# A vision tower on one core: an early stage with other transfers, preparations on other engines, and TensorE work in its gaps

## The edit

The transfers go out in another order: the embedding weights in three pieces between the chunks of the input, and the small constants ahead of the weights of queries and keys. The embedding weights are split by ScalarE (high) and VectorE (rest) in four groups instead of by GpSimd in six. GpSimd fills all the zeros, adds the biases to the position rows, and makes the rests of the query, key and value weights; their high parts and the small preparations of constants go to ScalarE, which also makes one of the three repeats. The keys are read by VectorE from the bank, with bias and mask in one operation, and `all_keys` is gone. TensorE gets four zero matmuls between the embedding and the queries and keys, the value products run one pair further ahead, and the product that puts in the mask uses 128 rows instead of 74. Semaphores are renamed to fit.

```diff
@@ -282,9 +283,9 @@
             return 7 if 3 <= u < FT and u % 2 else 3
 
 
+        WE_GROUPS = ((0, 1), (1, 2), (2, 4), (4, CHUNKS))
         WARM_UP = 9
-        POSITIONS = 16
-        PREP = 21
+        FILL_UP = 4
 
 
...
@@ -303,13 +304,14 @@
 
         @block.sync
         def _(sp):
-            sp.dma_start(we_raw[:, 0, :], w_emb[:, 0, :]).then_inc(we_first_in, 16)
             for c in range(CHUNKS):
+                if c == 3:
+                    sp.dma_start(we_raw[:, 2:, :], w_emb[:, 2:, :]).then_inc(we_in[2], 16)
+                if c < 2:
+                    sp.dma_start(we_raw[:, c, :], w_emb[:, c, :]).then_inc(we_in[c], 16)
                 sp.dma_start(x_raw[:, c, :], x_t[:, c, :]).then_inc(x_in[c], 16)
-                if c == 0:
-                    sp.dma_start(we_raw[:, 1:, :], w_emb[:, 1:, :]).then_inc(we_in, 16)
+            sp.dma_start(sm[:], small).then_inc(small_in, 16)
             sp.dma_start(wqk_raw[:], w_qk).then_inc(wqk_in, 16)
-            sp.dma_start(sm[:], small).then_inc(small_in, 16)
             sp.dma_start(wv_raw[:], w_v).then_inc(wv_in, 16)
             sp.dma_start(sel_raw[:], sel).then_inc(sel_in, 16)
...
@@ -337,48 +339,46 @@
         @block.gpsimd
         def _(pool):
             pool.memset(wqk_hi[:].bitcast(F32), 0.0).then_inc(pool_zero, 1)
-
-            for c in range(CHUNKS):
-                if c == 1:
-                    pool.memset(sel_sb[:].bitcast(F32), 0.0).then_inc(sel_zero, 1)
-                pool.wait_ge(we_first_in if c == 0 else we_in, 16)
-                pool.tensor_scalar(we_sb[:, c, 0:D], we_raw[:, c, :], 1.0, 1.0, ALU.mult, ALU.mult)\
-                    .then_inc(we_hi_done, 1)
-                pool.wait_ge(we_hi_done, c + 1)
-                pool.tensor_tensor(we_sb[:, c, 2 * P:3 * P], we_raw[:, c, 0:P], we_sb[:, c, 0:P].bitcast(F32),
-                                   ALU.subtract).then_inc(we_lo_done, 1)
-                pool.tensor_tensor(we_sb[:, c, D:2 * P], we_raw[:, c, P:D], we_sb[:, c, P:D].bitcast(F32),
-                                   ALU.subtract).then_inc(we_lo_done, 1)
-
-            pool.wait_ge(wqk_in, 16)
-            pool.wait_ge(pool_zero, 1)
-            pool.wait_ge(zero_fill, 1)
+            pool.memset(wqk_lo[:].bitcast(F32), 0.0).then_inc(pool_zero, 1)
+            pool.memset(queries[:], 0.0).then_inc(query_zero, 1)
+            pool.memset(values[:, :, :, :, VH * HD:VW], 0.0).then_inc(value_zero, 1)
+            pool.memset(ctx_t[:, :, TOKENS:PADDED], 0.0).then_inc(pool_zero, 1)
+            pool.memset(sel_sb[:].bitcast(F32), 0.0).then_inc(sel_zero, 1)
+
+            pool.wait_ge(small_in, 16)
+            for part, rows in (("a", P), ("b", DB)):
+                pos, bias, cls = (col(f"{n}_{part}", rows) for n in ("pos", "bemb", "cls"))
+                pool.tensor_scalar(pos[:, 1:SEQ], pos[:, 1:SEQ], bias, 1.0, ALU.add, ALU.mult)\
+                    .then_inc(positions_done, 1)
+                pool.tensor_scalar(pos[:, 0:1], pos[:, 0:1], cls, 1.0, ALU.add, ALU.mult).then_inc(positions_done, 1)
+            pool.wait_ge(pool_zero, 2)
             for r in range(2):
-                for w in range(2):
-                    dst = wqk_hi[:, w, r, :, DB:2 * DB]
-                    src = wqk_raw[:, w, r, :].rearrange("p (g c) -> p g c", g=QG)
-                    pool.tensor_scalar(dst, src, 1.0, 1.0, ALU.mult, ALU.mult).then_inc(wqk_hi_done, 1)
-                    pool.wait_ge(wqk_hi_done, 2 * r + w + 1)
-                    pool.tensor_tensor(wqk_lo[:, w, r, :, DB:2 * DB], src, dst.bitcast(F32),
-                                       ALU.subtract).then_inc(wqk_lo_done, 1)
-            pool.memset(queries[:], 0.0).then_inc(pool_zero, 1)
-
-            needs = ((2, 0), (2, 2), (4, 4))
-            for dst, src, (hi, lo) in zip(rep, (h_ahi, h_alo, h_bst), needs):
+                pool.wait_ge(wqk_hi_done, r + 1)
+                pool.tensor_tensor(wqk_lo[:, :, r, :, DB:2 * DB],
+                                   wqk_raw[:, :, r, :].rearrange("p w (g c) -> p w g c", g=QG),
+                                   wqk_hi[:, :, r, :, DB:2 * DB].bitcast(F32), ALU.subtract)\
+                    .then_inc(wqk_lo_done, 1)
+            pool.wait_ge(wv_hi_done, 1)
+            pool.tensor_tensor(wv_lo[:], wv_raw[:], wv_hi[:].bitcast(F32), ALU.subtract)\
+                .then_inc(wv_lo_done, 1)
+            pool.wait_ge(prep_hi_done, 5)
+            pool.tensor_tensor(wr_sb[:, :, 1], sm[:, COL["wr_a"][0]:COL["wr_b"][1]].rearrange("d (r e) -> d r e", r=2),
+                               wr_sb[:, :, 0].bitcast(F32), ALU.subtract).then_inc(prep_lo_done, 1)
+            pool.tensor_tensor(bd_lo[:], col("bd"), bd_hi[:].bitcast(F32), ALU.subtract).then_inc(prep_lo_done, 1)
+
+            for dst, src, hi, lo in ((rep[1], h_alo, 2, 2), (rep[2], h_bst, 4, 4)):
                 pool.wait_ge(h_hi_done, hi)
-                if lo:
-                    pool.wait_ge(h_lo_done, lo)
+                pool.wait_ge(h_lo_done, lo)
                 view = src[:].bitcast(F32).rearrange("d (s k) -> d s k", s=IMAGES)
                 pool.tensor_scalar(dst[:], view.unsqueeze(2).broadcast_to([P, IMAGES, VH, SEQ]), 1.0, 1.0,
-                                   ALU.mult, ALU.mult).then_inc(rep_done, 1)
+                                   ALU.mult, ALU.mult).then_inc(rep_lo_done, 1)
 
             pool.wait_ge(sel_in, 16)
             pool.wait_ge(sel_zero, 1)
             pool.tensor_scalar(sel_sb[0:40, :], sel_raw[:], 1.0, 1.0, ALU.mult, ALU.mult).then_inc(sel_done, 1)
-            pool.memset(ctx_t[:, :, TOKENS:PADDED], 0.0).then_inc(pool_zero, 1)
 
             pool.wait_ge(emb_done, 4)
-            pool.wait_ge(wqk_lo_done, 4)
+            pool.wait_ge(wqk_lo_done, 2)
             pool.wait_ge(wv_lo_done, 1)
             pool.wait_ge(sel_done, 1)
...
@@ -452,15 +452,45 @@
 
             act.wait_ge(prep_done, 1)
             act.activation(warm[:], eps[:], ACT.Exp).then_inc(warm_done, 1)
+            def embed_weights_hi(n):
+                c0, c1 = WE_GROUPS[n]
+                act.wait_ge(we_in[min(n, 2)], 16)
+                act.activation(we_sb[:, c0:c1, 0:D], we_raw[:, c0:c1, :], ACT.Copy).then_inc(we_hi_done, 1)
+
             for c in range(CHUNKS):
+                if c < len(WE_GROUPS):
+                    embed_weights_hi(c)
                 act.wait_ge(x_in[c], 16)
                 if c >= X_RING:
                     act.wait_ge(emb_chunk, c - X_RING + 1)
                 act.activation(x_hi[:, c % X_RING, :], x_raw[:, c, :], ACT.Copy).then_inc(x_hi_done, 1)
+            act.wait_ge(wqk_in, 16)
+            act.wait_ge(pool_zero, 1)
+            for r in range(2):
+                act.activation(wqk_hi[:, :, r, :, DB:2 * DB],
+                               wqk_raw[:, :, r, :].rearrange("p w (g c) -> p w g c", g=QG), ACT.Copy)\
+                    .then_inc(wqk_hi_done, 1)
             act.wait_ge(wv_in, 16)
             act.activation(wv_hi[:], wv_raw[:], ACT.Copy).then_inc(wv_hi_done, 1)
 
+            act.wait_ge(small_in, 16)
+            act.activation(ident_bf[:], col("ident"), ACT.Copy).then_inc(prep_hi_done, 1)
+            act.activation(causal_bf[:], col("causal"), ACT.Copy).then_inc(prep_hi_done, 1)
+            act.activation(bu1[:], col("bu"), ACT.Copy, bias=1.0).then_inc(prep_hi_done, 1)
+            act.activation(wr_sb[:, :, 0], sm[:, COL["wr_a"][0]:COL["wr_b"][1]].rearrange("d (r e) -> d r e", r=2),
+                           ACT.Copy).then_inc(prep_hi_done, 1)
+            act.activation(bd_hi[:], col("bd"), ACT.Copy).then_inc(prep_hi_done, 1)
+
+            def repeat(half):
+                cols = slice(half * IMAGES // 2, (half + 1) * IMAGES // 2)
+                view = h_ahi[:].bitcast(F32).rearrange("d (s k) -> d s k", s=IMAGES)[:, cols]
+                act.wait_ge(h_hi_done, 2)
+                act.activation(rep[0][:, cols], view.unsqueeze(2).broadcast_to([P, IMAGES // 2, VH, SEQ]), ACT.Copy)\
+                    .then_inc(rep_hi_done, 1)
+
             for n in range(4):
+                if n >= 2:
+                    repeat(n - 2)
                 half, res, dst = n % 2, (res_a, res_b)[n // 2], (h_ahi[:], h_bst[0:DB, :])[n // 2]
                 cols = slice(half * HALF, (half + 1) * HALF)
...
@@ -473,24 +503,17 @@
                 act.activation(experts_hi[:, lot, cols], stage[:, k % STAGES, :], ACT.Copy).then_inc(split_hi, 1)
 
 
-            act.wait_ge(emb_done, 4)
-            split_hi_piece(0)
-            split_hi_piece(1)
-
-            act.wait_ge(pool_zero, 2)
+            act.wait_ge(query_zero, 1)
             for g in range(QG):
-                act.wait_ge(qk_ps, 2 * g + 1)
-                if g >= 2:
-                    act.wait_ge(k_done, QH * (g - 1))
-                act.activation(all_keys[:, g % 2], qk_bank(g, 1), ACT.Identity,
-                               bias=sm[:, COL["bk"][0] + g:COL["bk"][0] + g + 1]).then_inc(all_keys_done, 1)
                 act.wait_ge(qk_ps, 2 * g + 2)
```

(92 more changed lines are left out.)

## The program it belongs to

```python
tok = einsum('bnd,de->bne', patchify(x), W_emb) + b_emb        # 16 images, 36 patches of 768
h = concat([cls, tok]) + pos_embedding                         # 16 x 37 tokens, 192 features
q, k, v = (einsum('bnd,hdk->bhnk', h, W) + b for W, b in (Wq, bq), (Wk, bk), (Wv, bv))
weights = softmax(where(causal, q @ k.T, -inf) / 4)            # per image and head, 37 x 37
h = layernorm(h + (weights @ v) @ Wo + bo)
top2 = top_k(h @ Wr + br, 2)                                   # 8 experts, inner size 192
gate, up = split(minimum(h @ Wgu + bgu, 7))
down = ((maximum(up, -7) + 1) * gate * sigmoid(1.702 * gate)) @ Wd + bd
out = layernorm(h + sum(softmax(top2) * down[chosen]))
```

## Baseline

| | before |
|---|---|
| median of 3 runs | 137.65 us (136.97 to 137.78) |
| profiled execution | 137.44 us, span 135.6 us |
| busy, PE / VectorE / ScalarE / GpSimd | 87% / 71% / 45% / 52% of the span |
| mean granted TensorE clock | 0.946 |

### Its profile

One profiled execution on the slowest core, in us unless ns is written; L12 is line 12 of the kernel. 1 busy time (PEld: TensorE's weight loads), 2 busy tenths in 40 slices (PEclk: granted clock), 3 DMA queues, 4 the chain that ended last, 5 costly groups with the idle time before them and its releaser, 6 DMA issues. The chain is left out here.

```text
span 135.6 us, 2670 instructions
## 1 busy us (share of the span) xinstructions
PE 117.5 (87%) x955; PEld 109.3 (81%) x955; DVE 96.9 (71%) x253; ACT 61.2 (45%) x131; POOL 70.3 (52%) x80
## 2 busy tenths in 40 slices
PE   6985899700999999999998999999999999999920
PEld 2584899600999999988887999999999999999810
DVE  5567499999479773967794976696865894644662
ACT  4373258004064674587676642444433342234421
POOL 7899999990039986687530424262422262422000
PEclk9999999975579999999999999999999999999985
DMA  4999800025002534330000000000000000000012
GB/s 95 372 402 317 333 4 7 0 58 154 0 0 46 171 107 116 106 106 0 5 0 0 0 7 0 0 0 0 5 0 0 0 0 7 0 0 0 0 58 76
DMA packets 4158, 8.66 MB, mean 64 GB/s; under 512 B 442, under 2 KB 1418, under 8 KB 4146
## 3 DMA queue, kind: packets, MB, share of 16 engines
q1 hardware_dynamic: 4146, 8.50, 19.8%
HBM read 8.04 MB, written 0.45 MB: 63 GB/s over the span
## 5 line engine op out<-in xcount | busy, mean ns | idle before, releaser
L417 POOL TENSOR_TENSOR hid_lo<-hid,hid_hi 128x256 fp32r<-128x256 f32 (+1 forms) x22 | 17.9, 816 | 36.7 <-ACT hid_hi L541 35.4
L550 ACT ACTIVATE glu<-bank,sm 128x256 f32<-128x256 f32 (+1 forms) x24 | 12.1, 507 | 30.2 <-PE bank L1115 30.2
L814 DVE TENSOR_SCALAR up<-bank,bu 128x256 f32<-128x256 f32 (+1 forms) x24 | 12.5, 522 | 13.4 <-PE bank L1115 13.4
L389 POOL TENSOR_TENSOR experts_lo<-stage,experts_hi 128x704 fp32r<-128x704 f32 x12 | 20.3, 1698 | 2.3 <-ACT experts_hi L473 2.1
L1161 PE MATMUL bank<-experts_hi,hid_hi 128*128 128x192 f32 (+1 forms) x60 | 16.2, 270 | 0.3 <-DVE hid_lo L841 0.3
L1161 PE MATMUL bank<-experts_hi,hid_lo 128*128 128x192 f32 (+1 forms) x60 | 16.2, 270 | 0.0
L1161 PE MATMUL bank<-experts_lo,hid_hi 128*128 128x192 f32 (+1 forms) x60 | 16.2, 270 | 0.0
L1115 PE MATMUL bank<-h_ahi,experts_hi 128*128 128x256 f32 (+1 forms) x48 | 14.9, 311 | 0.6 <-ACT glu L550 0.6
L1115 PE MATMUL bank<-h_bst,experts_lo 128*128 128x256 f32 (+1 forms) x48 | 14.3, 298 | 0.0
L1115 PE MATMUL bank<-h_bst,experts_hi 128*128 128x256 f32 (+1 forms) x48 | 14.3, 297 | 0.0
L1115 PE MATMUL bank<-h_ahi,experts_lo 128*128 128x256 f32 (+1 forms) x48 | 14.3, 297 | 0.0
(11 more groups left out here) (162 smaller groups left out, 341.6 us busy)
## 6 DMA issues: line engine op xcount, KB each, us to landing
stage<-w_experts SPq DMA_DIRECT2D x12, 352.0 KB, 3.1
x_raw<-x_t SPq DMA_DIRECT2D x6, 296.0 KB, 5.5
we_raw<-w_emb SPq DMA_DIRECT2D x1, 480.0 KB, 3.9
wqk_raw<-w_qk SPq DMA_DIRECT2D x1, 384.0 KB, 6.7
out<-result SPq DMA_DIRECT2D x2, 192.0 KB, 2.0
sm<-small SPq DMA_DIRECT2D x1, 271.5 KB, 7.1
sel_raw<-sel SPq DMA_DIRECT2D x1, 240.0 KB
wv_raw<-w_v SPq DMA_DIRECT2D x1, 192.0 KB, 7.5
```

Source lines behind the costliest of these rows:

```text
L389: pool.tensor_tensor(experts_lo[:, lot, cols], stage[:, k % STAGES, :], experts_hi[:, lot, cols].bitcast(F32), ALU.subtract).then_inc(spli ...
L417: pool.tensor_tensor(hid_lo[:, r, 0:n], hid[:, r, 0:n], hid_hi[:, r, 0:n].bitcast(F32), ALU.subtract).then_inc(hid_lo_done, 1)
L550: act.activation(glu[:, u % RING, 0:n], bank[GATE_BANK[u % 2]][:, 0:n], ACT.Gelu_apprx_sigmoid, bias=sm[:, COL["bg"][0] + t:COL["bg"][0] + ...
L814: dve.tensor_scalar(up[:, r, 0:n], bank[UP_BANK[u % 2]][:, 0:n], bu1[:, t:t + 1], LIMIT + 1.0, ALU.add, ALU.min).then_inc(up_done, 1)
```

## On the chip

The edit saved 4.6% of the run time.

The changed kernel takes 131.2 us (131.0 to 131.4) against 137.6 us: a ratio of 0.954, with a 95% interval of 0.951 to 0.957. A second set on the chip gave 0.947 (0.942 to 0.953). Four of ten executions of the changed kernel, and none of the kernel before, fell into a slower state of 136.3 to 136.7 us, the first profiled one with half the TensorE clock for some 14 us behind the attention; they are left out of the times, and lines shown of such an execution lie ahead of that stretch.

What follows compares the result with a forecast made beforehand. TensorE's hole before the first scores and the low clock behind it cost time; TensorE bounds the expert stage. Gains of 7.5, 2.6 and 1.0 us make 11.1, less 1 us given back: 127.6 us predicted, range 125.5 to 130.5.

Steps and rivals of the forecast that it cites:

- The forecast of the hole: Before the first scores: TensorE stands 7.4 us for VectorE's keys, which start at 28.73 us behind seven preparations beside busy GpSimd.
- the key products out of the banks at 6 us: Before the first scores: keys multiplied straight out of the banks as these fill, near 20 to 26 us.
- the first scores at 26.3 us, 7.5 us earlier: End of the hole before attention: first scores start near 26.3 us instead of 33.76, a gain of 7.5 us.
- way to no gain: GpSimd's repeats and first splits delay VectorE's residuals and keys about four times 1.7 us; 138 us; 0.03 within 1%, 0.02 slower.
- Its end was put near 15 us: Embedding ends near 15 us instead of 16.8, its weights' split handed to ScalarE and VectorE in larger pieces.
- queries and keys beginning about 1 us earlier: Behind the embedding: about 1 us earlier, as zero matmuls and ScalarE's longer list take back part of its gain.
- what the clock gives back: Behind the hole: about 5.3 us that ran at half clock cost 2.6 us less.
- 1.0 us for one pair's value products: Attention loop: one pair's value products leave it, filling TensorE earlier, a gain of 1.0 us.
- gave back 1.0: Attention loop: 1 us lost, as GpSimd's split of 1.7 us and probabilities of 0.9 us per pair pace it.

## Afterwards

### Why the forecast was right in direction and cause, and its gain too large

**What made the kernel faster.** In the kernel before, TensorE stood for 7.4 us in front of the first scores, and the end of that hole was set by GpSimd's list. VectorE's operations from SBUF to SBUF (the core's working memory; a bank is where TensorE leaves a result) hardly advanced beside GpSimd: seven small preparations took 5.9 us, the first key product took 1.8 us, until GpSimd's second weight split ended at 30.33 us, and the other eleven then ran at 0.3 us each. The change takes VectorE out of this in two ways at once: the preparations go to other engines, and the keys are read from the banks. Neither works alone. With only the five copies moved to ScalarE, the keys started 4.9 us earlier but took 8.95 us instead of 4.89, and the time fell by 0.5%. With only the keys read from the banks, the time rose by 1.1%, because the preparations still waited and the keys took 6.02 us behind them. With both edits, and nothing else of the change, the time fell by 2.8% to 133.6 us. The whole change gives 131.2 us, 4.6% less. What the rest of the change adds (the order of the transfers, the zero matmuls and the moved rests among it) is seen in the traces and was not tried alone. With the two edits VectorE still makes the value weights' rest and the values' zeros, 2.9 us of its time, between the token rests and the keys; the keys start at 24.16 us, in the changed kernel at 22.27. With the two edits alone the first scores come 1.9 us later than in the changed kernel's profile, and the span behind them is 0.8 us longer, with the clock at 0.62 from 30 to 33 us.

**The forecast of the hole was right in its cause, and in the length of the key products.** It said that preparations of 1.7 us beside a busy GpSimd kept VectorE from the keys. It put the key products out of the banks at 6 us, from 20 to 26 us; they took 6.0 us in every run, beside GpSimd or not. That they would not slow down beside GpSimd was assumed without a word, and that part was luck: read from SBUF they did slow down, and then moving the copies alone brought only 0.5%.

**The step that failed: the first scores at 26.3 us, 7.5 us earlier, with nothing in the sum for VectorE held up by GpSimd.** They started at 28.43 us in the profile of 130.71 us, 5.33 us earlier, and 29.26 in another. Most of the missing 2.1 us is one operation. The first token rest took 2.26 us instead of the 0.46 it had in the kernel before, because GpSimd was working through four rests of its own, three of which the change gave it. TensorE then waited 1.3 us for the last rests. With three of GpSimd's rests placed behind its repeats, the token rest took 0.66 us, the wait was gone, and the way from the zero matmuls to the first scores fell from 12.67 to 11.09 us; the first scores came at 26.61. The forecast had a danger of this kind as its way to no gain, four delays of 1.7 us by GpSimd's repeats and splits, but gave it nothing in the sum, and did not name the rests. One delay of 1.8 us by the rests happened. A second, of 0.5 us, came from a repeat: the last two token rests took 1.52 us instead of 1.02. It was still there with the three rests moved, where TensorE no longer waited. The other 0.5 us of the miss is the embedding. Its end was put near 15 us, with queries and keys beginning about 1 us earlier than the 16.89 us of before; the zero matmuls behind it started at 15.76 and 16.57 us in the two profiles of the changed kernel, and the first query and key product at 16.44 and 17.26. TensorE's wait for the split embedding weights, 1.9 us before, was still 1.0 and 1.9 us. Fetching the late weights earlier did not help: tried on top of the moved rests, it took away TensorE's wait of 0.5 us for weights and raised its wait for the input from 0.4 to 2.0 us, and the ratio was 0.945 against 0.942.

The Trainium skill says in "SBUF — State Buffer", section "SBUF: two separate sides", that VectorE and GpSimd share a pair of ports under an exclusive lock, that whichever starts first keeps it for the whole instruction, and that of VectorE's operations those in a two-port mode are concerned, and those with two SBUF inputs when GpSimd's instruction reads SBUF. The traces agree with that rule: 12 columns took 1.67 us beside a copy of GpSimd, and key products from SBUF went through at one per GpSimd instruction, while those from a bank took 0.50 us throughout. In which mode VectorE ran, no run here shows. Why the token rest waited for several GpSimd instructions in a row, and slipped in behind the first of them when two of the rests were taken off GpSimd, the runs leave open.

**The second step that failed: what the clock gives back.** The forecast counted 2.6 us for 5.3 us at half clock and 1.0 us for one pair's value products, and gave back 1.0 because GpSimd would then pace the loop. Measured behind the first scores were 1.37 us instead of 2.6. Nearly all of it lies in the first pairs: from the first scores to the third it is 3.99 us instead of 5.42, and from the fourth on the kernel before takes 94.1 us and the changed one 94.0. At full clock TensorE is not always the limit in these first pairs: it stood 0.9 us for the first pair's values, which VectorE reads only behind that pair's softmax steps. With that read moved ahead the wait came back one pair later, with 0.8 us, and the span behind the first scores fell by 0.3 us. The value products made ahead brought little, as the 1.0 us given back allowed for: behind the last pair's scores the span is 80.6 us instead of 80.8, and there TensorE newly waits 0.5 us for GpSimd's probabilities.

The two misses, 2.1 and 1.2 us, make up the difference of 3.1 us between the forecast of 127.6 and the 130.71 us of the profiled execution to within 0.3 us. The median of 131.2 us is 0.5 us above that execution; how long the embedding waits differs between executions, and the first profile of the changed kernel had its first scores 0.8 us later.

### What to carry to other kernels

When a small VectorE operation takes as long as the GpSimd instruction beside it, suspect that it is waiting. Here moving the work ahead of the keys alone only moved the wait to the keys: look where GpSimd's list ends, and what of VectorE's work can be fed from a bank instead of SBUF. Work that is handed to GpSimd to relieve VectorE should not run while VectorE has operations on SBUF that TensorE waits for. Time saved by a higher clock counts only in stretches where TensorE would still be the limit at that clock.

### What the runs showed of the hardware that was not expected

- A key product of VectorE from SBUF takes 0.3 us alone and up to 1.8 us beside GpSimd; the same product from a bank takes 0.50 us in either case. The source that was dearer alone was the faster one beside GpSimd.
- Of two engines with back-to-back work, VectorE can lose several rounds: its token rest took 2.26 us beside four rests of GpSimd, and 0.46 us in the kernel before, where it started just ahead of GpSimd's instruction.
- With the hole of 3.4 us that is left when the copies are moved and the keys read from the banks, and nothing else changed, the granted clock was 0.62 on average from 30 to 33 us; with the hole of 2.9 us that the preparations bring back when they are returned to VectorE in the changed kernel, it stayed at 1.00 from 26 to 36 us of the one execution that was profiled.
